# Attention scores as 64-row matmuls in pairs, with the rotary sums on GpSimd, and two shorter hand-overs in the feed-forward part

### Which function is being tuned?

```python
def rope(x):                      # cos, sin by position
    x1, x2 = split(x, 2, axis=-1)
    return concatenate([x1 * cos - x2 * sin, x2 * cos + x1 * sin], axis=-1)

q = rope(rmsnorm(layernorm(x)) @ q_w) * 128 ** -0.5     # 4 heads
k, v = rope(rmsnorm(ctx) @ k_w), rmsnorm(ctx) @ v_w     # 1 head
probs = softmax(where(mask, q @ k.T, MASK_FILL))
x = x + tanh(g_xattn) * ((probs @ v) @ out_w)

h = act_qdq(layernorm(x))         # act_qdq: one 16-bit scale per tensor, from its peak
up, gate = act_qdq(h @ w_up.T), act_qdq(h @ w_gate.T)   # weights of 4 bits by blocks of 32
gate = act_qdq(gate * sigmoid_u16(gate))
x = x + tanh(g_ffn) * (act_qdq(gate * up) @ w_down.T)
```

### Which lines change?

The rows of the query weights are reordered, so that one matmul result holds the first halves of two heads (or the last halves of the same two) on its 128 partitions. VectorE multiplies each result by the cosines and the sines as before, into a new buffer, and GpSimd forms the difference and the sum (`rotate`, two instructions of 128 x 512 for each pair of heads). The keys are laid out twice, on the upper and the lower 64 partitions. The scores of two tiles are made together: matmuls of 64 rows that alternate between the two halves of the partitions and write two banks, each for two heads, so that a tile still has eight. The mask is laid in by a matmul of 128 rows, of which only the first holds the mask and the others zero. The row maximum becomes two instructions, one for each bank. In the feed-forward part, the scale of the up product is formed before the last two gated units, the first two magnitudes of the gate go to ScalarE, and the first product unit before the down products is made in two halves.

```diff
-        QCS = view(72 * KB, [2, 2, NH, CHUNK], F32)
-        QC, QS = QCS[:, 0], QCS[:, 1]
+        RQ = view(72 * KB, [2, NH // 2, 2, CHUNK], F32)
+        TQ = view(88 * KB, [2, 4, CHUNK], F32)
...
-                nc.vector.tensor_reduce(NMX[:, m % 2, :], bank4[score_bank(m)], axis=AX.X, op=ALU.max,
-                                        negate=True).then_inc(max_ready, 1)
+                for e, bank in enumerate(pair_banks(m // 2)):
+                    last = nc.vector.tensor_reduce(NMX[:, m % 2, e:NH:2], bank4[bank][:, m % 2 * 2:m % 2 * 2 + 2, :],
+                                                   axis=AX.X, op=ALU.max, negate=True)
+                last.then_inc(max_ready, 1)
...
-                    dve.wait_ge(scores_ready, at(c * TPC - TPC - 1))
-                nc.vector.scalar_tensor_tensor(QCS[:, :, par, n, :], banks[QB[h % 2]][:, :].unsqueeze(1).broadcast_to([P, 2, CHUNK]),
+                dve.wait_ge(rot_ready, at(h // 2 - 2))
+                both = TQ[:, h // 2 % 2, 1:3, :] if n % 2 else TQ[:, h // 2 % 2, 0:4:3, :]
+                nc.vector.scalar_tensor_tensor(both, banks[QB[h % 2]][:, :].unsqueeze(1).broadcast_to([P, 2, CHUNK]),
                                                q_undo, TAB[:, par], ALU.mult, ALU.mult).then_inc(roped, 1)
...
+            last = CHUNKS // 2 - 1
+            second_half(last, late=True)
+            sigmoid_again(last, 2 * UPC - 2)
+            peak_of_up(CHUNKS - 1, UPC - 1, True)
             dve.wait_ge(up_peaked, at(UNITS - 1))
             step(nc.vector.tensor_reduce(u_row, u_peak, axis=AX.X, op=ALU.max), "u_row")
+            sigmoid_again(last, 2 * UPC - 1)
             dve.wait_ge(peaks, PK["up"])
             step(nc.vector.tensor_scalar(tmp[:, 0:1], u_all, s_x, None, ALU.mult))
             scale_of(s_u, i_u, tmp[:, 0:1], QMAX)
             step(nc.vector.tensor_scalar(c_u, i_u, s_x, None, ALU.mult), "c_u")
...
+            for e in range(2):
+                gated(last, 2 * UPC - 2 + e)
...
-            negated_gate(0)
-            gate_magnitude(0)
+            dve.sem_inc(ng_ready, 1)
+            dve.sem_inc(ga2_ready, 1)
...
+            def half_unit(q, up, par):
+                step(nc.vector.scalar_tensor_tensor(OI[:, 0, 0:CHUNK], G[:, q, 0:CHUNK], c_p, up[:, 0:CHUNK], ALU.mult,
+                                                    ALU.mult))
+                step(nc.vector.tensor_copy(OH[:, par, 0, :], OI[:, 0, 0:CHUNK]))
+                nc.vector.tensor_tensor(OL[:, par, 0, :], OI[:, 0, 0:CHUNK], OH[:, par, 0, :],
+                                        ALU.subtract).then_inc(half_ready, 1)
...
+                    if ups is not None and k == 0:
+                        half_unit(q, up, par)
+                        up, part = up[:, CHUNK:], slice(CHUNK, PAIR)
+                        nc.vector.scalar_tensor_tensor(OI[:, s, part], G[:, q, part], c_p, up, ALU.mult,
+                                                       ALU.mult).then_inc(oi_ready, 1)
+                        dve.wait_ge(oi_ready, at(q))
+                        nc.vector.tensor_copy(OH[:, par, 1, :], OI[:, s, part]).then_inc(oh_ready, 1)
+                        dve.wait_ge(oh_ready, at(q))
+                        nc.vector.tensor_tensor(OL[:, par, 1, :], OI[:, s, part], OH[:, par, 1, :],
+                                                ALU.subtract).then_inc(ol_ready, 1)
+                        continue
...
+                    scored = bank4[pair_banks(m // 2)[n % 2]][:, m % 2 * 2 + n // 2, :]
+                    last = nc.scalar.activation(EX[:, m % 2, n, :], scored, ACT.Exp,
...
+            act.wait_ge(gg_ready, at((CHUNKS - 1) * UPC + 1))
+            nc.scalar.activation(AB[:, 0, :], G[:, (CHUNKS - 1) * UPC, :], ACT.Abs).then_inc(ga_first, 1)
+            nc.scalar.activation(AB[:, 1, :], G[:, (CHUNKS - 1) * UPC + 1, :], ACT.Abs).then_inc(ga_ready, 1)
             act.wait_ge(steps, marks["c_u"])
-            act.wait_ge(gg_ready, at(UNITS - 1))
-            act.wait_ge(st_lu, 16 * UPC)
...
-            def scores(m):
-                c, par, tt, b = place(m)
-                pe.wait_ge(roped, at(c * NH + NH - 1))
-                if bank_before(m) is not None:
-                    pe.wait_ge(exp_ready, at(bank_before(m)))
-                bank = score_bank(m)
-                nc.tensor.matmul(bank4[bank], ONES[0:1, :], MBR[0:1, b].unsqueeze(1).broadcast_to([1, NH, CTX]),
-                                 start=True, stop=False)
-                for n in range(NH):
-                    nc.tensor.matmul(bank4[bank][:, n, :], QC[:, par, n, tt * P:(tt + 1) * P], KT[:, b, 0, :],
-                                     start=False, stop=False)
-                    last = nc.tensor.matmul(bank4[bank][:, n, :], QS[:, par, n, tt * P:(tt + 1) * P], KT[:, b, 1, :],
-                                            start=False, stop=n == NH - 1)
-                last.then_inc(scores_ready, 1)
+            def scores(i):
+                c, par, tt, b = place(2 * i)
+                pe.wait_ge(rot_ready, at(2 * c + 1))
+                if pair_before(i) is not None:
+                    pe.wait_ge(exp_ready, at(2 * pair_before(i) + 1))
+                for bank in pair_banks(i):
+                    nc.tensor.matmul(bank4[bank], ONES, MBR[:, b].unsqueeze(1).broadcast_to([P, 4, CTX]),
+                                     start=True, stop=False)
+                for e in range(2):
+                    cols = slice((tt + e) * P, (tt + e + 1) * P)
+                    for pr in range(2):
+                        for r in range(2):
+                            for half, bank in enumerate(pair_banks(i)):
+                                rows = slice(half * (P // 2), (half + 1) * (P // 2))
+                                last = nc.tensor.matmul(bank4[bank][:, 2 * e + pr, :], RQ[rows, par, pr, r, cols],
+                                                        KT[rows, b, r, :], start=False, stop=(e, pr, r) == (1, 1, 1))
+                last.then_inc(scores_ready, 2)
...
-            scores(1)
-            scores(2)
...
+            scores(1)
             for m in range(TILES):
                 if m + HEAD_AHEAD < TILES:
                     query(m + HEAD_AHEAD)
                 if m < NH:
                     pe.wait_ge(steps, marks[f"vwl1{m - 1}" if m else f"vwl0{NH - 1}"])
                     values(1, m)
-                for t in scores_at(m):
-                    scores(t)
+                for i in pairs_at(m):
+                    scores(i)
                 output(m)
...
-                pe.wait_ge(ol_ready, at(o // 2))
+                if o == 0:
+                    pe.wait_ge(half_ready, 1)
+                else:
+                    pe.wait_ge(ol_ready, at(o // 2))
...
+            def rotate(g):
+                c, pr = divmod(g, 2)
+                pool.wait_ge(roped, at(2 * g + 1))
+                if pr == 0:
+                    pool.wait_ge(scores_ready, at(c * TPC - TPC - 1))
+                t = TQ[:, g % 2]
+                nc.gpsimd.tensor_tensor(RQ[:, c % 2, pr, 0, :], t[:, 0, :], t[:, 2, :], ALU.subtract)
+                nc.gpsimd.tensor_tensor(RQ[:, c % 2, pr, 1, :], t[:, 1, :], t[:, 3, :], ALU.add).then_inc(rot_ready, 1)
...
+            rotate(0)
+            rotate(1)
...
+                if m + HEAD_AHEAD < TILES and (m + HEAD_AHEAD) % 2:
+                    rotate((m + HEAD_AHEAD) // 2)
...
-def score_bank(m):
-    return (2, 3, 4)[m % 3] if m < FOUR_FROM else (7, 2, 3, 4)[(m - FOUR_FROM) % 4]
-def bank_before(m):
-    same = [t for t in range(m) if score_bank(t) == score_bank(m)]
+def pair_banks(i):
+    return (2, 3) if i < 4 or i % 2 else (4, 7)
+def pair_before(i):
+    same = [t for t in range(i) if pair_banks(t) == pair_banks(i)]
     return same[-1] if same else None
...
-def scores_at(m):
-    return [t for t in range(3, TILES) if m == (t - 3 if t <= SOFTMAX_AHEAD_FROM else t - 4)]
+def pairs_at(m):
+    return [i for i in range(2, TILES // 2) if m == (2 * i - 3 if i < TILES // 2 - 1 else 2 * i - 4)]
```

More of the change, by code:

```diff
@@ L265, in flamingo_kernel @@
         idents = sem("idents")
+        ga_first, half_ready = sem("ga_first"), sem("half_ready")
         half_ident = sem("half_ident")
@@ L288, in flamingo_kernel @@
             "norm_ready", "prh_ready", "prl_ready", "attn_ready", "h_ready", "h_stats"))
+        rot_ready = event("rot_ready")
         dev_ready, squared = event("dev_ready"), event("squared")
@@ L468, in rope_keys @@
                 k1, k2 = KVN[:, :, 0, 0:HH], KVN[:, :, 0, HH:]
-                r1, r2 = KR[:, :, 0:HH], KR[:, :, HH:]
+                r1, r2 = KR[:, :, 0:HH], KR2[:, :, 0:HH]
                 dve.wait_ge(ld_small, 16 * N_SMALL)
@@ L479, in rope_keys @@
                 dve.wait_ge(steps, n_steps[0])
-                posted(nc.vector.tensor_copy(KR2[:, :, 0:HH], r2))
-                posted(nc.vector.tensor_scalar(KR2[:, :, HH:], r1, -1.0, None, ALU.mult))
+                posted(nc.vector.tensor_copy(KR[:, :, HH:], r1))
```

(43 more changed lines are left out.)

### What does the profiler show before the change?

The page is one execution under the profiler, slowest core; times in us unless marked ns, Lnnn a source line. Parts: engine busy times, 40 slices in busy tenths (PEclk is TensorE's granted clock), DMA queues, the critical chain, the costliest instruction groups (busy, mean ns, idle before and its releaser), DMA issues.

```text
span 1139.4 us, 15647 instructions
## 1 busy us (share of the span) xinstructions
PE 1021.3 (90%) x4957; PEld 497.3 (44%) x4957; DVE 869.6 (76%) x1412; ACT 601.2 (53%) x988; POOL 139.5 (12%) x131
## 2 busy tenths in 40 slices
PE   4989999999899999999999999998002999999998
PEld 2545555555644444444444444443000444444443
DVE  6778889745689988887688889999999944555551
ACT  5456677656323333333799997766799321211220
POOL 1345565653000000000000000000000000000000
PEclk9989999999999999999999999999555999999999
DMA  9963878666855556668988872233995454444440
GB/s 281 277 147 81 222 167 209 148 144 132 206 161 171 184 172 197 189 210 243 265 295 308 290 247 119 110 133 128 241 368 217 185 185 167 167 164 151 148 161 37
DMA packets 197602, 217.26 MB, mean 191 GB/s; under 512 B 141234, under 2 KB 150706, under 8 KB 195378
## 3 DMA queue, kind: packets, MB, share of 16 engines
q1 hardware_dynamic: 196736, 216.57, 62.0%
q10 hardware_dynamic: 818, 0.13, 0.1%
HBM read 106.56 MB, written 76.55 MB: 161 GB/s over the span
## 4 chain that ended last, share of the span: by engine, by line
PE 85%; issue 8%; DVE 4%; ACT 1%; DMA 0%; POOL 0%; POOLq 0%; ACTq 0%; DVEq 0%
PE bank L1276 42%; PE bank L1349 19%; PE bank L1223 7%; PE bank L1194 5%; PE bank L1365 3%; PE bank L1209 3%; PE bank L1211 2%; PE bank L1287 1%; PE bank L1206 1%; PE bank L1164 1%; PE bank L1159 1%; DMA arena<-in_L_xattn_rms_scale 0%; DVE arena L396 0%; DVE arena L536 0%; ACT arena L950 0%
## 5 line engine op out<-in xcount | busy, mean ns | idle before, releaser
L1276 PE MATMUL bank<-arena 128*128 (+1 forms) x2232 | 481.9, 379 | 0.0
L1276 PEld LDWEIGHTS bank<-arena 128*128 128x128 f16 x2232 | 218.4, 98 | 263.1
L1349 PE MATMUL bank<-arena 128*128 128x512 f16 x1008 | 217.7, 379 | 0.0
L1078 ACT ACTIVATE arena<-bank,arena 128x512 f32<-128x512 f32 x180 | 125.4, 703 | 153.7 <-PE bank L1276 125.4
L1349 PEld LDWEIGHTS bank<-arena 128*128 128x128 f16 x1008 | 98.6, 98 | 118.9
L1140 ACT ACTIVATE arena<-arena 128x1024 int16<-128x1024 f32 x42 | 48.3, 1149 | 162.4 <-DMA arena<-up_scratch 138.2
L865 DVE SCALAR_TENSOR_TENSOR arena<-arena 128x1024 int16<-128x1024 int16 x48 | 61.4, 1280 | 75.0 <-ACT arena L1140 74.6
L1159 PE MATMUL bank<-arena 128*128 128x512 f16 (+1 forms) x45 | 14.6, 483 | 88.0 <-DVE arena L848 82.4
L1194 PE MATMUL bank<-arena 128*128 128x512 f16 x384 | 90.3, 387 | 3.4 <-DVE arena L536 3.4
L1223 PE MATMUL bank<-arena 128*128 128x512 f16 x384 | 87.5, 379 | 0.0
L1385 POOL PARTITION_ALL_REDUCE arena<-arena x6 | 3.1, 513 | 601.5 <-DVE arena L745 259.0
(11 more groups left out here) (196 smaller groups left out, 1277.4 us busy)
## 6 DMA issues: line engine op xcount, KB each, us to landing
arena<-up_scratch SPq DMA_DIRECT2D x84, 512.0 KB, 4.9
gate_scratch<-arena SPq DMA_DIRECT2D x48, 512.0 KB, 3.8
arena<-gate_scratch SPq DMA_DIRECT2D x48, 512.0 KB, 4.9
up_scratch<-arena SPq DMA_DIRECT2D x48, 512.0 KB, 3.0
h_scratch<-arena SPq DMA_DIRECT2D x8, 1024.0 KB, 5.3
arena<-h_scratch SPq DMA_DIRECT2D x8, 1024.0 KB, 4.8
arena<-in_x SPq DMA_DIRECT2D x7, 1024.0 KB, 11.0
out<-arena SPq DMA_DIRECT2D x7, 1024.0 KB, 4.4
```

The lines of the kernel that those rows point to most:

```text
L1078: nc.scalar.activation(STG[:, k % 3, o % 2, :], banks[o % MM][:, :], ACT.Copy, scale=(u_undo if up else g_undo)[:, o:o + 1]).then_inc(stg_ ...
L1276: last = nc.tensor.matmul(banks[o % MM][:, :], W[:, W_AT[o], a, k, :], XT[:, cx, x_part, k, :], start=i == 0, stop=i == 3 * KD - 1)
L1349: last = nc.tensor.matmul(banks[par * TPC + tt][:, :], part[:, par, o, tt * P:(tt + 1) * P], WD[:, o // KD, :, a, o % KD, :], start=i == 0 ...
```

### How long did it take before?

| | |
|---|---|
| time, median of 3 runs | 1141.35 us (1139.79 to 1143.59) |
| time of the profiled execution | 1141.21 us |
| its span | 1139.4 us |
| TensorE busy (PE) | 1021.3 us, 90% |
| VectorE busy (DVE) | 869.6 us, 76% |
| ScalarE busy (ACT) | 601.2 us, 53% |
| GpSimd busy (POOL) | 139.5 us, 12% |
| TensorE's share of the chain that ended last | 85% |

### What happened to the run time?

Slower: a run takes 1.8% more time than it did.

The changed kernel takes 1162.47 us (median of 4 runs, 1161.67 to 1165.34) against 1142.46 us for the kernel before beside it: the ratio is 1.0184, with a 95% interval from 1.0159 to 1.0209. It is slower by 20 us, where 20 us less were forecast. (The ratio and its interval are taken from the single runs; the medians alone give 1.0175.)

What follows compares the result with a forecast made beforehand. The prediction took TensorE to bound the attention stage, with VectorE next. A gain of 20 us there, less 4 us for the rotation, plus 3.6 us in the feed-forward part, gave about 20 us less: 1121 us, between 1109 and 1134.

Steps and rivals of the forecast that it cites:

- their price: Attention stage: the rotation between queries and scores was to add 4 us in all.
- TensorE sets the pace before: Attention stage: TensorE, busy for all of the 40 us, was taken to set 7.48 us a tile.
- the halves of the rows run side by side: Score matmuls: two row halves overlap, so scores fall from 1.89 to about 0.95 to 1.1 us a tile.
- The gain of 20 us: Attention stage: 0.75 us less for each of some 27 tiles, minus 20 us.
- VectorE's busy time would be the next limit: Attention stage: VectorE, about 6.3 us a tile plus some 0.15 us, would be nearly full at 6.6 us a tile.
- GpSimd rises from 4.4 to 5.5 us a tile, still inside: Attention stage: two GpSimd instructions of 1.1 us each for every two tiles were to fit its time.
- 2 us at the start: Start of the attention stage: the rotation between queries and scores was to add 2 us.
- 2 us of waits at chunks: Attention stage: chunks whose first scores wait for the rotation were to add 2 us.
- The feed-forward part: Feed-forward part: up scale and half first unit together were to save 3.6 us.
- The up scale: Feed-forward part: the up scale no longer waits for two gated units, minus 2.4 us.
- The half unit: Feed-forward part: half a first unit instead of 2.47 us before the down products, minus 1.2 us.
- The way to the other side that was named: Attention stage: halves run in turn, scores about 1.9 us, GpSimd slows VectorE; about 1146 us; chance of slower 0.07.

### Why was the prediction wrong?

The main cause of the outcome, 20 us slower where 20 us faster were forecast, is the rotation's sums on GpSimd. With the sums left out for all chunks but the first (and the same matmuls), the kernel took 1134.5 us, 0.52% less than before, and with them 1162.5 us, 1.84% more: they cost 2.4%, about 27 us. The step of the prediction that failed is their price: it found room for them in GpSimd's busy time and counted 4 us in all. The runs divide the 27 us into three parts, each known to some 3 or 4 us:

- About 10 us are TensorE's wait for the sums. With the sums made in the same place but read by nobody, the kernel took 1150.5 us (ratio 1.0094 in place of 1.0184).
- About 10 us are their place. They stand ahead of the gate weights that ScalarE takes before its next exponentials, so they lengthen a circle through GpSimd, ScalarE and VectorE: from 7.1 to 9.5 us in the turns that carry two pieces of gate weights besides, and by 0.1 to 1.0 us in the others. Moved to the end of the turn, still unread, they left 1143.1 us (ratio 1.0007).
- About 7 us are the work itself, which costs them at the end of the turn too. In the turns that also carry gate weights, GpSimd's queue then runs without a gap for 7.81 us. That the full queue makes all of the 7 us was argued from the trace, and not tried.

In the profiled executions the attention stage ends at 307.26 us in the changed kernel, at 294.12 us with the sums unread, at 287.34 us with them unread at the end of the turn, and at 277.87 us without them. By this the parts are 13, 7 and 9 us, so which of them is the largest is not settled. They also belong to this place in GpSimd's queue: at the end of the turn the wait alone costs about 33 us (a ratio of 1.0292 with the sums read, 1.0007 unread). With the sums ahead of the normalisation the complete kernel took 1157.1 us (ratio 1.0155), which the noise does not tell from the changed kernel's 1.0184.

Point by point:

- That TensorE sets the pace before, and that the halves of the rows run side by side, was right. The scores fell from 1.89 to 1.0 us a tile, and where TensorE had its inputs it made a tile in 6.44 us instead of 7.48 us, more than the 0.75 us that was counted.
- The gain of 20 us, counted as 0.75 us for 27 tiles because VectorE's busy time would be the next limit, failed. The other engines were already as slow as TensorE. Over 16 tiles their circle (normalise, gate weights, exponentials, inverse of the row sums, normalise) took 7.70 us a tile before and 7.66 us without the sums, against TensorE's 7.48 us. Of those turns, three in four take 5.7 to 8.3 us and one in four 8.9 to 11.1 us. In the longest, where VectorE forms the statistics of four further tiles, VectorE was busy for 10.24 of 11.10 us. So VectorE was the limit in the longest turn, and the order of the waits in the turns of 7.1 us, where VectorE was busy for 4.05 us. Without the sums, TensorE gained 12.4 us from the second output tile to the end of the stage (203.8 to 191.4 us), and not 20: 0.7 us to the end of those 16 tiles, and 11.8 us behind them, where the rows of x are nearly all prepared.
- "GpSimd rises from 4.4 to 5.5 us a tile, still inside" failed as the test of what the sums cost. The throughput did fit, with 27.63 of 40 us busy, but the sums, 2.46 us for a pair of heads, delayed what stood behind them in GpSimd's queue and were late for TensorE. Priced as 2 us at the start and 2 us of waits at chunks, they took about 27 us for the chunks behind the first alone.
- The start was also mis-sized: plus 2 us were forecast, and the second output tile began 8.6 us later (88.59 against 79.95 us). Of these 6.5 us are there with only the first chunk's sums. The first scores wait for sums, and two tiles are then made together at the lower clock: 3.79 us at a granted clock of 0.50 before the first maximum can start, at 49.40 us instead of 43.97 us.
- The clock was left out of the sum. Before, the granted clock was 1.00 from 90 to 250 us. After, with TensorE waiting, it was 0.95, and 12 matmuls behind a wait of 3.59 us took 4.44 us instead of 2.75 us.
- The feed-forward part was right in its sum, 3.65 us against 3.6 us, though not in its terms, and in part by luck. The up scale was there 2.9 us sooner, but the two gated units moved behind it, so the product unit came only 1.0 us sooner. Even that is not steady: with the same feed-forward part behind other attention stages, the time from the last up product to the first down product was 90.0 to 92.2 us, against 92.0 us before. The half unit gave 0.9 us. No term of the prediction counted the other 1.7 us, from the first 144 down matmuls, which ran at a granted clock of 1.00 instead of 0.95.
- The way to the other side that was named, score matmuls one after the other with GpSimd slowing VectorE (1146 us), had the direction but not the cause: the matmuls overlapped, and VectorE's products took 1.28 us before and after.

With VectorE making the sums in place of GpSimd, the kernel took 1149.4 us, still 0.55% slower than before. TensorE still waited 4.5 us for sums from 90 to 250 us, against 14.1 us; whether the rest is VectorE's greater load was not tried.

### What carries over to other kernels?

When one engine is full, look for the next limit among circles as well as among busy shares: follow one tile from an engine through the others and back to the same instruction of the next tile, and compare that time with the full engine's pace. Take the mean of many turns, not one: here single turns of 7.1 us looked faster than the full engine's 7.48 us, while 16 turns took 7.7 us on average. If there is no slack, the full engine can gain little, and work added in the circle lengthens it, however idle its engine looks. Work that is moved to a half-idle engine that works in order has to be priced by what stands behind it in that queue, and by who waits for the result.

### What did the runs show of the hardware?

GpSimd's sums mostly took 1.27 us each, but 2.78 and 1.57 us beside a VectorE product of two operands in SBUF and the conversion behind it. The timeline of the changed kernel, at 95 to 101 us and at 245 us (L1460 is GpSimd's normalisation):

```profile
96.05 2.24 DVE L584 TENSOR_TENSOR arena<-arena 128x1536 int16<-128x1536 f32 x1
96.63 2.78 POOL L1454 TENSOR_TENSOR arena<-arena 128x512 f32<-128x512 f32 x1
...
245.15 1.73 DVE L584 TENSOR_TENSOR arena<-arena 128x1536 int16<-128x1536 f32 x1
245.31 2.46 POOL L1460 TENSOR_TENSOR arena<-arena 128x512 f32<-128x512 f32 x1 [3.68 <-DVE arena L531]
```

This agrees with the Trainium skill, GPSIMD Engine Reference, Specifications, which lists GpSimd's SBUF interfaces as shared with VectorE, with contention for VectorE's instructions with two SBUF inputs. In these lines the instruction that started second was the longer one: the product took 2.24 us when a normalisation was running as it started (95.64 to 96.68), and 1.73 us when it started first, where the normalisation took 2.46 us instead of 1.04 us. The kernel before shows the same 2.24 and 1.73 us, so VectorE lost nothing more by it in the changed kernel; the longer sums are part of what the sums cost.
